# Token transposes inside the gate/up part of an attention and mixture-of-experts kernel, and the order of its gathers

**Profile.** How to read it: one execution, slowest core, us unless ns; L and a number is a source line. 1 busy time by engine, 2 the same in 40 slices (tenths; PEclk the granted TensorE clock), 3 DMA queues, 4 the chain that set the end, 5 groups by cost and what they waited for, 6 DMA issues and landing times.

```text
span 2845.8 us, 43244 instructions; the slowest of 8 cores (2778.6 to 2845.8 us)
## 1 busy us (share of the span) xinstructions
PE 2262.7 (80%) x17104; PEld 1465.4 (51%) x17248; DVE 740.3 (26%) x1359; ACT 656.5 (23%) x1016; POOL 312.9 (11%) x332
## 2 busy tenths in 40 slices
PE   2887388888888799998999999979989999993000
PEld 1433144444444344775777667757767767772000
DVE  4453255655551000110111111101111111112555
ACT  1231155555563111111111111111111111111111
POOL 0001200000000000211111111111111111101110
PEclk8999699999988899999999999999999999997555
DMA  9331011010026721698989379992965931105998
GB/s 215 130 119 20 8 20 27 16 23 16 16 45 112 154 69 37 141 147 187 200 171 206 94 140 234 148 186 59 195 126 126 200 92 51 45 31 200 308 309 274
DMA packets 97909, 348.51 MB, mean 122 GB/s; under 512 B 32898, under 2 KB 41136, under 8 KB 78512
## 3 DMA queue, kind: packets, MB, share of 16 engines
q0 software_dynamic: 43648, 219.19, 39.2%
q1 hardware_dynamic: 54064, 126.55, 13.5%
HBM read 944.26 MB, written 81.83 MB: 361 GB/s over the span
## 4 chain that ended last, share of the span: by engine, by line
PE 71%; DMA 11%; DVE 6%; another core or an unknown queue 4%; issue 4%; ACT 3%; SPq 1%; DVEq 0%; ACTq 0%; POOL 0%; POOLq 0%
PE pp L694 16%; PE pp L679 16%; PE pp L681 16%; PE pp L547 7%; PE pp L649 6%; DMA OUT<-outb 6%; DMA xbuf<-X 2%; PE pp L494 2%; PE pp L586 2%; PE pp L664 2%; ACT eb L720 2%; PE pp L575 2%; DMA SPS<-sm 1%; PE pp L589 1%
## 5 line engine op out<-in xcount | busy, mean ns | idle before, releaser
L679 PE MATMUL pp<-xTb,gupw 128*128 128x256 bf16 x4048 | 886.5, 273 | 1.1 <-DVE xTb L956 1.1
L681 PE MATMUL pp<-xTb,gupw 128*128 128x256 bf16 x4048 | 886.5, 273 | 0.0
L694 PE MATMUL pp<-dwnw,he 128*128 128x512 bf16 x1978 | 451.0, 388 | 44.8 <-DMA dwnw<-DWN,idw 38.4
L947 DVE TENSOR_TENSOR he<-silu_t,pp 128x256 bf16<-128x256 bf16 x253 | 106.6, 421 | 1261.1 <-ACT silu_t L774 1252.3
L679 PEld LDWEIGHTS pp<-xTb,gupw 128*128 128x128 bf16 x4048 | 396.5, 98 | 49.6 <-issue 1.3
L681 PEld LDWEIGHTS pp<-xTb,gupw 128*128 128x128 bf16 x4048 | 396.5, 98 | 48.8 <-issue 0.2
L694 PEld LDWEIGHTS pp<-dwnw,he 128*128 128x128 bf16 x2024 | 199.7, 100 | 289.5 <-issue 67.6
L547 PE MATMUL pp<-xnT,wq 128*128 128x512 bf16 x1022 | 260.9, 402 | 56.3 <-DVE qT L832 54.6
L774 ACT ACTIVATE silu_t<-pp 128x256 bf16<-128x256 f32 x253 | 96.9, 383 | 776.7 <-PE pp L681 776.7
L720 ACT ACTIVATE eb<-pp,negc 128x672 bf16<-128x672 f32 (+9 forms) x256 | 227.1, 910 | 136.8 <-PE pp L575 136.4
L649 PE MATMUL pp<-woT,qT 128*128 128x512 bf16 x1003 | 227.2, 387 | 24.7 <-ACT sm L766 20.6
(11 more groups left out here) (153 smaller groups left out, 1331.1 us busy)
## 6 DMA issues: line engine op xcount, KB each, us to landing
YD<-yb SPq DMA_DIRECT2D x184, 256.0 KB, 3.6
xbuf<-X SPq DMA_DIRECT2D x18, 1024.0 KB, 7.4
outb<-X SPq DMA_DIRECT2D x16, 1024.0 KB, 7.8
OUT<-outb SPq DMA_DIRECT2D x16, 1024.0 KB, 12.7
wq<-WQ POOLq DMA_DIRECT2D x16, 512.0 KB, 5.0
XN<-xnb SPq DMA_DIRECT2D x16, 512.0 KB, 3.8
woT<-WO POOLq DMA_DIRECT2D x4, 2048.0 KB, 15.0
SPS<-sm SPq DMA_DIRECT2D x64, 128.0 KB, 1.8
```

The costliest lines, as they stand in the source:

```text
L679: e.matmul(bank(gi % 3)[:, 0:256], gupw[:, hg, k * 256:k * 256 + 128], xTb[:, k, :], start=(k == 0), stop=False)
L681: mm = e.matmul(bank(gi % 3)[:, 256:512], gupw[:, hg, k * 256 + 128:k * 256 + 256], xTb[:, k, :], start=False, stop=(k == 15))
L694: mm = e.matmul(bank(3 + d % 3), he[:, k, j * 128:(j + 1) * 128], dwnw[:, n, k, :], start=(k == 0), stop=(k == 10))
L947: e.tensor_tensor(he[:, hg, :], silu_t[:, gi % 2, :], bank(gi % 3)[:, 256:512], ALU.mult).then_inc(sHe, 1)
```

**Starting point.**

- time, median of 3 runs: 3086.69 us (2857.96 to 3134.75)
- profiled execution, its own time: 2847.37 us
- its span, slowest core (core 4): 2845.8 us; the others 2778.6 to 2832.4 us
- mean granted TensorE clock of the cores: 0.914 to 0.927
- PE / DVE / ACT / POOL busy, share of the span: 80% / 26% / 23% / 11%
- gate/up matmuls L679 and L681, 273 ns each, x4048 each: 16% of the chain each
- down matmuls L694, 388 ns each: 16% of the chain
- token transposes L664: 2% of the chain
- gather queue (software_dynamic): 219.19 MB, 39.2% of 16 engines' span

**Reference program.**

```python
xn = _layernorm(x, axis=-1)                       # x: (4, 4096, 2048)
s = attention(xn)       # 32 query heads, 8 key heads of 64, ALiBi bias, output projection
h = xn.reshape(-1, D)                             # experts: E = 8, H = 1408, D = 2048
logits = h @ router_w.T
probs = softmax(logits)
vals, idx = lax.top_k(probs, 2)
vals = vals / vals.sum(axis=-1, keepdims=True)
for e in range(8):                                # combine[:, e] is 0 where e was not chosen
    gate, up = split(h @ gate_up_proj[e].T, 2)
    y = silu(gate) * up @ down_proj[e].T
    out += combine[:, e] * y
x = x + s * silu(out)
```

**Change tried.** The diff gives `xTb` a second buffer, calls the transposes and the copies of the next block a quarter at a time after groups 3, 5, 7 and 9 of this block's gate/up, and on GpSimd puts the wait for the transposes of block b, with the gather of block b + 1's token rows, ahead of the gathers of block b's gate/up weights.

```diff
-        xTb = sbuf5("xTb", [128, 16, 256], BF16)
+        xTb = sbuf5("xTb", [128, 2, 16, 256], BF16)
...
         def pool_moe(e, last_gup, last_gul, last_dwn):
             for b in range(NBLK):
-                if b:
-                    pool_gates(e, b, last_gup, last_gul)
                 if b + 1 < NBLK:
                     e.wait_ge(sTb, 4 * (b + 1))
                     pool_tokens(e, b + 1)
+                if b:
+                    pool_gates(e, b, last_gup, last_gul)
                 for n in range(4):
...
-        def pe_tokens(e, b):
-            e.wait_ge(sXg, 32 * (b + 1))
+        def pe_tokens(e, b, q):
+            tb = b * 4 + q
+            if q == 0:
+                e.wait_ge(sXg, 32 * (b + 1))
+            if tb >= 2:
+                e.wait_ge(sTc, tb - 1)
+            for kk in range(4):
+                for j in range(2):
+                    k = q * 4 + kk
+                    mm = e.transpose(bankh(6 + tb % 2)[:, kk * 256 + j * 128:kk * 256 + j * 128 + 128],
+                                     xg[:, j, k * 128:(k + 1) * 128], eye[:])
+            mm.then_inc(sTb, 1)
+
+        def pe_moe(e):
             for q in range(4):
...
+                pe_tokens(e, 0, q)
             for b in range(NBLK):
                 e.wait_ge(sTc, 4 * (b + 1))
                 for hg in range(11):
...
                     mm.then_inc(sGU, 1)
-                if b + 1 < NBLK:
-                    pe_tokens(e, b + 1)
+                    if hg in (3, 5, 7, 9) and b + 1 < NBLK:
+                        pe_tokens(e, b + 1, (hg - 3) // 2)
                 e.wait_ge(sHe, 11 * (b + 1))
...
         def dve_moe(e):
             for b in range(NBLK):
                 if b == 0:
-                    dve_tokens(e, 0)
+                    for q in range(4):
+                        dve_tokens(e, 0, q)
                 for hg in range(11):
...
-                if b + 1 < NBLK:
-                    dve_tokens(e, b + 1)
...
+                    if hg in (3, 5, 7, 9) and b + 1 < NBLK:
+                        dve_tokens(e, b + 1, (hg - 3) // 2)
+
+        def dve_tokens(e, b, q):
+            tb = b * 4 + q
+            e.wait_ge(sTb, tb + 1)
+            e.tensor_copy(xTb[:, b % 2, q * 4:q * 4 + 4, :].rearrange("p a b -> p (a b)"),
+                          bankh(6 + tb % 2)).then_inc(sTc, 1)
```

More of the change, by code:

```diff
@@ L653, in pe_program @@
             pe_moe(e)
-        def pe_tokens(e, b):
-            e.wait_ge(sXg, 32 * (b + 1))
-            for q in range(4):
[L658 to L669, removed]
+        def pe_tokens(e, b, q):
[11 more added lines that the diff above has]
+        def pe_moe(e):
+            for q in range(4):
+                pe_tokens(e, 0, q)
             for b in range(NBLK):
@@ L678, in pe_moe @@
                     for k in range(16):
-                        e.matmul(bank(gi % 3)[:, 0:256], gupw[:, hg, k * 256:k * 256 + 128], xTb[:, k, :],
+                        e.matmul(bank(gi % 3)[:, 0:256], gupw[:, hg, k * 256:k * 256 + 128], xTb[:, b % 2, k, :],
                                  start=(k == 0), stop=False)
-                        mm = e.matmul(bank(gi % 3)[:, 256:512], gupw[:, hg, k * 256 + 128:k * 256 + 256], xTb[:, k, :],
+                        mm = e.matmul(bank(gi % 3)[:, 256:512], gupw[:, hg, k * 256 + 128:k * 256 + 256], xTb[:, b % 2, k, :],
                                       start=False, stop=(k == 15))
                     mm.then_inc(sGU, 1)
-                if b + 1 < NBLK:
-                    pe_tokens(e, b + 1)
+                    if hg in (3, 5, 7, 9) and b + 1 < NBLK:
+                        pe_tokens(e, b + 1, (hg - 3) // 2)
                 e.wait_ge(sHe, 11 * (b + 1))
```

**After the run.** The edit cost 5.5% of the run time.

The changed kernel takes 3009.33 us (median of 4 runs, 3004.37 to 3016.44). Against runs of the kernel before it is slower by a ratio of 1.055, with a 95% interval of 1.0498 to 1.0601. The median of before stands far above its lowest times because in some executions one die runs slower at a lower granted clock; the ratios of this document compare undisturbed runs alone. The two runs of before in the ratio above took 2848.19 and 2857.96 us, and five more, taken with the experiments, 2832.64 to 2845.85 us.

A forecast was written before the change was run, and what follows sets the result against it. TensorE was taken to bound the 23 expert blocks, with gathers nearly bounding the 7 expert changes. From 2850 us, 10 for spread transposes and 140 for late weight requests gave 2995 us, range 2895 to 3080 us.

The forecast's parts named there:

- The cause: Request order on GpSimd, the large term: waiting for the transposes sends the first gate/up piece out about 24.5 us later.
- the start of the sum at 2850 us: Time of the kernel before from which the forecast counted, adding 10 and 140 us to reach 2995 us.
- 140 us for the late request: TensorE waiting for gate/up, then down weights: five expert changes at about 24 us, two with slack at about 10.
- "a little" for a lower clock: Small unsized addition within the 140 us, for TensorE running at a lower clock after its waits for weights.
- The 100 us for an expert: Transfer of one expert's 17.3 MB at 172 GB/s with the DMA engines busy all the time.
- the 24.5 us by which the first piece was to be late: Delay of the first gate/up request at a change of expert; second piece 14 us, third 4 us.
- The rival with faster transfers: Pieces queued together move well over 200 GB/s, absorbing the later start: about 2865 us; within 2% had chance 0.11.
- The transposes: Spreading them inside gate/up gives back 1.5 us and costs about 2 per block: some 10 us lost, or nothing.
- The earlier token rows matter little: Earlier token-row gathers change little, since no wait for them stands out; no time was added for them.

**Why the prediction was right about the cause, and which steps of its sum failed.**

**The cause.** The change made GpSimd wait for the last transposes of the block ahead before it asked for any gate/up weights of the next expert. The first of four weight pieces then went out 28.7 us later than before (in the one block measured), at each of 7 changes of expert, and TensorE stood for the weights: 90.5 us on core 7, where it had not waited for them before. With a late request alone put into the kernel before, some 24 us for the first piece, and nothing else of the change, core 0 took 1601.4 us for its expert blocks, where the changed kernel took 1601.3 and the kernel before 1429.3. With the first three pieces asked for at their old times and the rest of the change kept, the ratio to before was 1.003 (0.9975 to 1.0085) instead of 1.055. So the cause is shown from both sides.

**The step that failed first, the start of the sum at 2850 us.** The forecast of 2995 us was called slower with a chance of 0.86, and counted from 2850 us. The time known beforehand was a median of 3086.69 us, and against that the same 2995 us reads as a gain of 92 us. A forecast that starts 237 us below the median has to say why, and this one did not. The runs showed that the low start was a fair one, since undisturbed runs of before took 2832.64 to 2857.96 us, and that the change is a loss: 3009.33 us, a ratio of 1.055, which is 157 us on 2853 us, the mean of the two runs of before that the ratio rests on.

**The step that was mis-sized: 140 us for the late request.** It was summed as five changes of expert at 24 us and two at 10, as two seemed to have slack, with "a little" for a lower clock. A late request of some 24 us alone measured 172 us on core 0 (1601.4 - 1429.3), that is 24.6 us on average for each of the seven, so no slack is left to see. The 100 us for an expert had counted its weights alone; with token rows and stores on the same engines, two loads on core 7 took 124 and 117 us in the kernel before. In the changed kernel it cost more: against the changed kernel with a second row buffer, in which GpSimd has no such wait, the blocks took 187 us more on core 0 (1601.3 - 1414.4) and 193 us more on core 7 (1600.7 - 1408.1). Two things were left out of the 24.5 us by which the first piece was to be late. The transposes, now between the groups that GpSimd waits for, lengthen that stretch by 1.8 us, and the two gathers of token rows, 1.2 us each, go out ahead of the weights.

Part of the difference is the clock. TensorE's busy time in the expert blocks rose by 39 us on core 0 (1365.81 to 1405.11 us) and 46 us on core 7 for the same instructions. The windows view of the changed kernel, core 7, shows where: the stretch behind a wait of 7.5 us for weights, and the next (us, busy time of PE, PEld, DVE, ACT and POOL, granted clock, DMA share, GB/s):

```profile
1354.20:1358.40 4.20, 4.20 (x21) 3.01 (x22) 0.00 (x0) 0.00 (x0) 0.00 (x0) 0.51 0.98 215
1358.40:1367.00 8.60, 8.60 (x85) 7.76 (x84) 1.44 (x3) 0.77 (x2) 0.00 (x0) 1.00 0.97 215
```

At 0.51 of full speed, the lower of its two levels (1.2 GHz), TensorE issued 21 matmuls in 4.20 us. At 1.00 gate/up matmuls start 0.11 us apart, so the 21 would have taken 2.3 us, and 1.9 us were lost. Of the 20 waits for gate/up weights on this core, 14 were followed by 4 us at a granted clock of 0.50 to 0.64, and six by 4 us at 1.00. Fourteen times 1.9 us gives an estimate of 27 us; the other 19 of the 46 us lie elsewhere, for instance in the 4 us at 0.50 behind a wait of 6.1 us for down weights, and were not split further. The Trainium skill ("TensorE: Matmul & The Clock Gate", section "What's actually happening") says that the clock of an array that has been idle is 1.2 GHz and that activity raises it to 2.4 GHz; the trace agrees, with 0.51 after the wait and 1.00 in the next stretch.

**The total came near by luck.** 10 and 140 us were forecast for the blocks. Measured were some 190 us for the late request, and a gain of 15 to 17 us instead of a loss of 10 for the rest of the change when token rows need no wait (1414.4 against 1429.3 us on core 0, 1408.1 against 1425.1 on core 7). The two errors partly cancel.

**The rival with faster transfers: fell.** It was thought possible that pieces queued together move at well over 200 GB/s and so make up for the later start. In one block of the changed kernel (core 7) token rows and two weight pieces, 1.05 + 2 x 3.15 = 7.35 MB as stored, were asked for from 1303.91 us on, and the second piece had landed at 1353.93 us: 147 GB/s. Rates above 200 GB/s did come, 222 GB/s for all queues in the next 30 us, but only after TensorE had stood for the second piece. That whole load, from the first request until the DMA engines fell idle, took some 120 us at 195 GB/s for all queues together, with the engines busy for 0.99 of the time; two loads in the kernel before, also on core 7, took 124 us at 190 and 117 us at 203 GB/s, with the engines as busy (0.99 and 0.98). So asking for the pieces together raised the rate by nothing that could make up for a start 28.7 us later.

**The transposes: sized about right.** The forecast was that spreading them gives back 1.5 us and costs 2 us for each block, some 10 us in all. The 32 transposes took 1.8 us in the block, and blocks without a load took 60.7 to 60.9 us on core 0 instead of 60.4. With three of the four weight pieces back at their old times the blocks took 10.6 us more than before on core 0 and 11.9 us more on core 7, although that sum also holds waits for token rows and shorter waits for down weights, which nearly cancel. The transposes' waits for their copies, 21 us, did go away, but the wait for the block's last silu and product, which they had hidden, came out in their place: 32 to 34 us on core 7.

**"The earlier token rows matter little": wrong.** This term was put at nothing, because in the kernel before no wait for them stands out; there the transposes came at the end of gate/up. Once the transposes start after group 3, the rows are wanted much earlier. With the old order of requests and the spread transposes, TensorE waited 80.9 us for token rows on core 7 (seven waits). With a second row buffer, the rows ahead of the weights and the weights at their old times, the wait was gone, and the ratio to before was 0.9907 (0.987 to 0.9945): the blocks took 65 to 67 us less than with the rows behind the weights. So one half of the change, rows ahead of the weights, is worth having once the transposes are spread; the loss comes from buying it with a wait that the weights had to share.

**What to carry to other kernels.**

Where one queue feeds a stage whose transfers end just in time, look at what stands in front of the queue's next request: a wait put there for one buffer's sake delays every later request in program order. In this kernel the delay came out whole: a first request some 24 us late cost 24.6 us for each load on core 0, the lower clock behind the waits included. A wait that is cheap where it stands may hide another, so moving it off the path gains only what is left of it: here 21 us of waiting went away and 32 to 34 us appeared. If a small transfer must overtake large ones, give it a second buffer, so that it can be asked for without a wait; here that turned a ratio of 1.055 into 0.9907.

**What the runs showed of the hardware that was not expected.**

When the four gate/up gathers were issued back to back at the end of gate/up, in the kernel before with the late request alone, VectorE's copies of the transposed tokens came late on cores 4 to 7 but not on cores 0 to 3: the transposes waited 51 to 58 us for those copies on cores 4 to 7, and 20 to 21 us on cores 0 to 3, as before. Timeline of core 7 in a block that loads no expert:

```profile
1220.31 0.42 DVE L947 TENSOR_TENSOR he<-silu_t,pp 128x256 bf16<-128x256 bf16 x1 [3.24 <-issue]
1220.55 0.99 POOL L438 DMA_INDIRECT gupw<-GUL,ig  x1 [0.27 <-issue]
1222.04 2.24 DVE L956 COPY xTb<-pp 128x1024 bf16<-128x1024 bf16 x3 [1.31 <-remote]
```

The same point on core 1:

```profile
1193.05 0.42 DVE L947 TENSOR_TENSOR he<-silu_t,pp 128x256 bf16<-128x256 bf16 x1 [3.07 <-ACT silu_t L774]
1193.39 1.28 DVE L956 COPY xTb<-pp 128x1024 bf16<-128x1024 bf16 x2
1193.46 0.99 POOL L438 DMA_INDIRECT gupw<-GUL,ig  x1 [0.27 <-issue]
```

On core 7 the copy starts half a microsecond after the last gather has left GpSimd; on core 1 two copies run beside that gather. The block took 63.7 us on core 7 and 60.4 on core 1. The Trainium skill ("SBUF — State Buffer", section "Who interferes with whom") says that VectorE and GpSimd share a pair of ports as an exclusive lock, but that a VectorE instruction with at most one input in SBUF does not contend for it outside the modes that use both ports. These copies read PSUM; if they ran outside those modes, cores 0 to 3 agree with the page, and the late copies of cores 4 to 7 are not explained by it. In which mode they ran, whether the gathers caused the delay, and why the dies differ were not settled.
